# Graph network layer on one core: both ends of the last stage are reordered

### Which function is being tuned?

```python
N, E, F = (25000, 12500, 256)
feat = jnp.concatenate([x[dst], x[src], edge_attr], axis=1)
h = silu(feat @ w_full1.T + b_full1) @ w_full2.T + b_full2
score = sigmoid(_bn(h, gamma_int, beta_int))
m = silu(feat @ w_n1.T + b_n1) @ w_n2.T + b_n2
out = segment_sum(score * m, dst, num_segments=N)
r = relu(x + _bn(out, gamma_bn, beta_bn))
return _layernorm(x + r, axis=-1)
```

### What was edited?

In the second half of the last stage:

- TensorE multiplies two pieces of chunk 0 by the identity into a bank that nobody reads, after the last square of the first half.
- Chunk 1 has no identity products; VectorE adds all five rows of x instead of four.
- Chunk 0's variance, inverse and shift are computed before VectorE turns to chunk 1, ScalarE norms it before squaring chunk 1, and its store is issued right behind those squares.
- From chunk 3 of the order on, each store is issued on ScalarE's queue behind the norms of its own chunk and the next root, ahead of the squares, where it stood behind the squares.
- In positions END-2 and END-1 ScalarE norms one row and GpSimd four (three and two before); in END ScalarE norms two and VectorE three (ScalarE two, GpSimd one, VectorE two before). The root of END-1 stands between END's third and fourth square.

```diff
--- before.py
+++ after.py
@@ -1177,13 +1177,15 @@
                 if SEQ[q] == C:
                     return range(1), range(0), range(0)
                 if q == END:
-                    return range(2), range(2, 3), range(3, RJ)
+                    return range(2), range(0), range(2, RJ)
+                if q >= END - 2:
+                    return range(1), range(1, RJ), range(0)
                 return range(NA), range(NA, RJ), range(0)
 
             def put(eng, q):
                 c = SEQ[q]
                 eng.wait_ge(normed, q + 1)
-                eng.wait_ge(normed_pool, q + 1 - (q >= pos(C)))
+                eng.wait_ge(normed_pool, q + 1 - (q >= pos(C)) - (q == END))
                 if q == END:
                     eng.wait_ge(normed_dve, 1)
                 eng.dma_start(out[NMAIN:N, :] if c == C else out_v[:, c, :], home_x(c)).then_inc(out_first[c] if c < 2 else out_done, 16)
@@ -1274,6 +1276,11 @@
                             pe.wait_ge(t_kept, C)
                         for at, to in pieces:
                             pe.matmul(z[:, at:to], ident[:, :], xs[:, at:to], start=True, stop=False)
+                    if q == 0:
+
+                        pe.wait_ge(t_squared, MC * (C + 1))
+                        for at, to in pieces[:2]:
+                            pe.matmul(bank[:, DB, :], ident[:, :], xs[:, at:to], start=True, stop=True)
                     if c != LAST:
                         if q == 0:
                             pe.wait_ge(diag_ready, 1)
@@ -1286,7 +1293,7 @@
 
                                 pe.wait_ge(spread_ready, 1)
                                 pe.matmul(bank[:, MB, F:2 * F], ones[:, :], spread[:, :], start=True, stop=True).then_inc(spread_turned, 1)
-                        if not whole:
+                        if not whole and c != 1:
                             pe.matmul(z[0:n, row(0)], ident[0:n, 0:n], xs[:, row(0)], start=False, stop=False)
                     if q == 0:
                         pe.wait_ge(shift_ready, 1)
@@ -1302,7 +1309,7 @@
             def _(pool):
                 edges_pool(pool)
                 for q, c in enumerate(SEQ):
-                    if c == C:
+                    if c == C or q == END:
                         continue
                     pool.wait_ge(coef, q + 1)
                     for j in norm_rows(q)[1]:
@@ -1379,7 +1386,7 @@
                         dve.wait_ge(t_scaled, 1)
                         added_first, more = 0, xr[:, 1, :]
                     elif 0 < c < C:
-                        added_first, more = 1, xs
+                        added_first, more = int(c > 1), xs
                     if added_first < RJ:
                         w = slice(added_first * F, W)
                         dve.tensor_tensor(z[:, w], z[:, w], more[:, w], ALU.add).then_inc(x_added, 1)
@@ -1429,13 +1436,16 @@
                                              op0=ALU.mult, op1=ALU.mult).then_inc(coef, 1)
 
                 for q in range(END + 1):
-                    if q >= 2:
+                    if q >= 3:
                         invert(q - 2)
                         shift_of(q - 2)
-                    if q == 1:
-
+                    y_of(q, [] if q < 2 else variance_steps(q - 1))
+                    if q == 0:
                         dve.wait_ge(scale_turned, 1)
-                    y_of(q, [] if q == 0 else variance_steps(q - 1))
+                        for part in variance_steps(0):
+                            part()
+                        invert(0)
+                        shift_of(0)
                     if q == 2:
                         dve.tensor_copy(spread, bank[:, MB, F:2 * F]).then_inc(scale_ready, 1)
                 invert(END - 1)
@@ -1472,11 +1482,11 @@
                                        accum_out=square_sum[:, h, s:s + 1]).then_inc(t_squared, 1)
                 bn_std(act, n_var[:, :], n_var_ready, n_std_ready)
 
-                def squares(q):
+                def squares(q, js=None):
 
                     c = SEQ[q]
                     n, xs = parts(c), home_x(c)
-                    for j in range(rows(c)):
+                    for j in js or range(rows(c)):
                         i = rows_to(q) + j
                         act.wait_ge(y_ready, i + 1)
                         if i >= 2:
@@ -1496,14 +1506,22 @@
                         last = act.activation(y, y, ACT.Identity, bias=one(row_shift, q, j), scale=one(row_rstd, q, j))
                     last.then_inc(normed, 1)
 
-                for q in range(END + 1):
-                    if q >= 3:
-                        put(act, q - 3)
-                    if q >= 2:
-                        norm(q - 2)
-                    if q >= 1:
-                        root(q - 1)
+                squares(0)
+                root(0)
+                norm(0)
+                squares(1)
+                put(act, 0)
+                root(1)
+                squares(2)
+                for q in range(3, END):
+                    norm(q - 2)
+                    root(q - 1)
+                    put(act, q - 2)
                     squares(q)
+                norm(END - 2)
+                squares(END, range(3))
+                root(END - 1)
+                squares(END, range(3, RJ))
                 put(act, END - 2)
                 norm(END - 1)
                 root(END)
```

### What does the profiler show before the change?

How to read it: one execution, slowest core, us unless ns; L and a number is a source line. 1 busy time by engine, 2 the same in 40 slices (tenths; PEclk the granted TensorE clock), 3 DMA queues, 4 the chain that set the end, 5 groups by cost and what they waited for, 6 DMA issues and landing times.

```text
span 969.0 us, 15112 instructions
## 1 busy us (share of the span) xinstructions
PE 884.8 (91%) x4878; PEld 737.7 (76%) x4878; DVE 649.3 (67%) x1704; ACT 568.3 (59%) x1273; POOL 411.5 (42%) x438
## 2 busy tenths in 40 slices
PE   4999999999999999999999999999606889899993
PEld 3888888888888888887888888888606668787772
DVE  3455565665657566568777777767405997888996
ACT  3344445435443543535767766567215995998997
POOL 5754363445436345300566666666560001223222
PEclk9999999999999999999999999999857999999997
DMA  7998898899669669832587888776459984998995
GB/s 167 249 274 233 253 290 261 246 251 305 158 191 293 191 181 245 244 103 77 127 196 179 208 207 190 180 187 112 58 76 348 421 324 157 363 348 308 347 336 236
DMA packets 166054, 220.91 MB, mean 228 GB/s; under 512 B 63717, under 2 KB 128499, under 8 KB 165995
## 3 DMA queue, kind: packets, MB, share of 16 engines
q1 hardware_dynamic: 137128, 157.54, 51.5%
q0 software_dynamic: 23488, 38.42, 20.3%
q10 hardware_dynamic: 5378, 24.29, 6.1%
HBM read 130.43 MB, written 89.78 MB: 227 GB/s over the span
## 4 chain that ended last, share of the span: by engine, by line
PE 57%; DMA 20%; POOL 13%; issue 5%; DVE 2%; ACT 2%; SPq 0%; POOLq 0%; ACTq 0%; DVEq 0%
PE bank L924 32%; POOL node_table L467 12%; DMA node_table<-sums,cur 10%; PE bank L932 8%; PE bank L1283 7%; DMA rest<-node_table 5%; PE bank L906 4%; DMA rest<-in_x 3%; PE bank L1294 2%; PE bank L1256 1%; PE bank L1290 1%; POOL land L428 1%; DMA xr<-in_x 1%; DMA g<-in_src 1%; DMA out_rows<-xr 1%
## 5 line engine op out<-in xcount | busy, mean ns | idle before, releaser
L428 POOL DMA_INDIRECT land<-in_x,cur x196 | 191.2, 976 | 58.9 <-issue 52.1
L467 POOL DMA_INDIRECT node_table<-sums,cur x98 | 160.5, 1637 | 118.8 <-DMA node_table<-sums,cur 60.4
L668 DVE TENSOR_TENSOR x_lo<-bank,x_hi 128x512 fp32r<-128x512 f32 (+1 forms) x102 | 68.1, 669 | 92.4 <-ACT x L497 49.6
L924 PE MATMUL bank<-x_hi,w1h_hi 128*128 128x512 f32 (+1 forms) x300 | 122.1, 407 | 0.7 <-DVE x_lo L668 0.7
L924 PE MATMUL bank<-x_hi,w1m_hi 128*128 128x512 f32 (+1 forms) x300 | 122.4, 408 | 0.0
L493 ACT ACTIVATE x_hi<-bank 128x512 fp32r<-128x512 f32 (+1 forms) x102 | 59.3, 583 | 104.9 <-PE bank L906 104.9
L924 PE MATMUL bank<-x_lo,w1h_hi 128*128 128x512 f32 (+1 forms) x300 | 117.6, 392 | 0.0
L924 PE MATMUL bank<-x_hi,w1h_lo 128*128 128x512 f32 (+1 forms) x300 | 117.4, 391 | 0.0
L924 PE MATMUL bank<-x_hi,w1m_lo 128*128 128x512 f32 (+1 forms) x300 | 116.5, 388 | 0.0
L924 PE MATMUL bank<-x_lo,w1m_hi 128*128 128x512 f32 (+1 forms) x300 | 115.8, 386 | 0.0
L1283 PE MATMUL bank<-work,rest 128*128 128x128 f32 x680 | 86.4, 283 | 7.3 <-DMA rest<-in_x 4.1
(11 more groups left out here) (196 smaller groups left out, 2144.8 us busy)
## 6 DMA issues: line engine op xcount, KB each, us to landing
node_table<-zero SPq DMA_DIRECT2D x25, 1024.0 KB, 11.1
rest<-node_table SPq DMA_DIRECT2D x34, 640.0 KB, 11.2
rest<-in_x SPq DMA_DIRECT2D x32, 640.0 KB, 6.9
out_rows<-rest ACTq DMA_DIRECT2D x30, 640.0 KB
x_turned<-x SPq DMA_DIRECT2D x22, 768.0 KB, 4.4
x<-x_turned SPq DMA_DIRECT2D x22, 768.0 KB, 4.3
land<-in_edge_attr SPq DMA_DIRECT2D x96, 128.0 KB, 6.2
drow<-in_dst SPq DMA_DIRECT2D x48, 256.0 KB, 5.8
```

What stands on the lines that cost most here:

```text
L428: pool.indirect_dma_start(out=land[0:r, slot, kind, t, :], out_offset=None, in_=x, in_offset=bass.IndirectOffsetOnAxis(ap=cur[0:r, slot, k ...
L467: pool.indirect_dma_start(out=table, out_offset=bass.IndirectOffsetOnAxis(ap=cur2[0:r, g % 2, t:t + 1], axis=0), in_=sums[0:r, g % 2, t, : ...
L668: dve.tensor_tensor(x_hl[1][:, k, 0:n], bank[:, TURN + k % 2, 0:n], x_hl[0][:, k, 0:n].bitcast(F32), ALU.subtract).then_inc(lo_ready, 1)
L924: last = pe.matmul(bank[:, first + c, 0:n], w[wi][:, k, c * P:(c + 1) * P], x_hl[vi][:, k, 0:n], start=(k == 0 and j == 0), stop=(k == KC ...
```

### How long did it take before?

| | us |
|---|---|
| median of 3 executions | 973.89 |
| lowest and highest | 970.13, 980.68 |
| the profiled execution's own time | 970.78 |
| its span in the profile | 969.0 |

### What did the forecast say?

It took TensorE's 3.64 us per chunk as the last stage's pace, with ScalarE and VectorE nearly gapless and DMA soon full, so only the ends would move: 973.9 - 3.4 (ends) + 0.7 (rival) = 971.2 us, range 965.5 to 976.

### What happened to the run time?

Slower: a run takes 0.51% more time than it did.

| | us |
|---|---|
| changed kernel, median of 13 executions | 978.28 (976.12 to 983.04) |
| kernel before, median of 13 | 974.58 (968.81 to 980.68) |
| ratio to before | 1.0051, 95% interval 1.0029 to 1.0072 |
| the changed kernel's profiled execution: own time, span | 981.85, 980.1 |

The kernel became slower by half a per cent: 3.7 us between the medians, 5.0 by the ratio. The two spans differ by 11.1 us, but 5.2 us of that had arisen before the change acts: the first load of the last stage is issued at 728.26 us in one trace and at 733.44 in the other. Executions of one kernel scatter by 7 to 12 us, a part of it before the last stage, so traces are compared by stretches inside that stage.

What follows compares the result with a forecast made beforehand.

Steps and rivals of the forecast that it cites:

- one rival: Middle of last stage: store ahead of squares makes ScalarE wait 0.2 us in 37 chunks, 7.4 us; weighted 0.1.
- Front, spare products: Start of the stage's second half: two spare products fill TensorE's idle time and keep its clock up, minus 1.3 us.
- Front, chunk 1 without identity products: Chunk 1: dropping identity products saves 0.4 us, but chunk 2 then waits for its load; counted as nothing.
- Front, chunk 0 stored at once: Chunk 0: store issued about 4 us earlier while DMA engines have room, its buffer's reload sooner; minus 0.7 us.
- Tail: Last chunks: ScalarE sheds norms, last root about 1.8 us sooner, VectorE's third norm 0.45 us back; net minus 1.4 us.
- the sum of the other terms: Both ends of the second half: 1.3 (spare products) + 0.7 (chunk 0's store) + 1.4 (tail) = 3.4 us gained.

Runs made afterwards that it cites:

- the tail alone: Kernel before with only the new division of norms in the last positions and END-1's root between END's squares: 973.11 us, ratio 0.9989 (0.9958 to 1.002).

### Why was the prediction wrong?

The forecast was 971.2 us, 2.7 less than before, and the kernel came out 0.51% slower (1.0029 to 1.0072), at 978.28 us, outside the range that ended at 976.

**The main cause.** Of the change's parts one costs more than all others bring: each store stands on ScalarE's own queue behind the norms of its own chunk, ahead of the squares. The queue waits for the end of the last norm, then spends 0.34 us on issuing the store, and only then starts the next square. ScalarE does nothing for 0.37 us in 31 of the 36 chunks whose store was moved so. Where ScalarE waits for no other engine its work fills the chunk's 3.64 us already, so its period becomes 4.05 us. That part alone, put into the kernel before, took 987.2 us against 975.3 (ratio 1.0128, 1.0059 to 1.0198). With the stores put back behind the squares and the rest of the change kept, the loss was gone (975.1 us, 0.9997). With the same stores moved behind one square, at nearly the same moment, the kernel took 970.5 us (0.9948, 0.9918 to 0.9978). So what costs is that nothing runs on ScalarE beside the issue, and not the store's traffic. The wait for the norms has its part in it, since it keeps the issue from starting while they run; no run took it away alone. The changed kernel's trace shows it: the store's issue at 926.16, right behind the norm that ended at 926.13, and the next square at 926.61.

The Trainium skill states in "DMA: Bandwidth & Descriptors", section "Anatomy of one DMA", that a DMA's semaphore wait takes place on the sequencer that issues it, before dispatch. By that rule whatever stands behind the store on ScalarE's queue waits too, and the trace agrees, with 0.37 us idle 31 times.

**The step that failed.** The forecast counted nothing for the middle of the stage but a tenth of one rival. It saw the main cause as its strongest way to the other side (the store stands right behind its norms, ScalarE, without slack, waits about 0.2 us in each of 37 chunks, of which there are 36, 7.4 us, end near 978) and then took a tenth of it, 0.7 us. Both the weight and the piece were too small. The piece is the issue itself plus the start of the next instruction, 0.37 us, and the issue stood in the trace before with 0.34 us; it was hidden there beside a square. Nothing in the profile spoke for a tenth: from TensorE's first sum of a chunk to its last the changed kernel's trace has 157.0 us against 149.4, so 7.6 us where 0.7 were counted.

ScalarE was not without slack, though. It waited 13.7 us for VectorE in the kernel before and 7.3 in the changed one, so 5.2 of its 11.6 us of new idle time remained; the first squares behind the stores were 0.03 us slower, 0.9 us in all. TensorE, which works ahead, felt the loss only in places. Up to the fifteenth chunk its sums came as early as in the kernel before, and up to the 40 left-over rows in the middle it had lost 2.0 of the 7.6 us. At the next chunk it lost 1.7 more: there it idles in both kernels and its granted clock falls, but it idled 2.67 us in place of 2.05, and 20 products took 4.61 us in place of 3.94. Over four chunks it lost nothing, and 3.8 us over the 14 chunks before the last one. The rival's full price of 7.4 us would have come near this by luck: the piece was half of the real one, and no slack was taken off.

**Front, spare products: 1.3 us foretold, 1.6 us found.** Two products that nobody reads were to fill TensorE's idle time and keep its clock up. From the start of the first half's last square to the first chunk's sum it was 7.8 us before and 6.2 in the changed kernel. In the kernel before TensorE's granted clock had fallen to 0.50, the level of 1.2 GHz, after 2.03 us without products; with the spare ones it was 1.00. A window of the kernel before (the last three numbers are the granted clock, the DMA share and GB/s):

```profile
800.00:802.00 2.00, 2.00 (x10) 1.91 (x10) 0.42 (x2) 0.00 (x0) 0.00 (x0) 0.50 0.00 0
```

It is no gain in every execution: with the stores alone moved and no spare products, TensorE stood idle for the same 2.03 us and the clock stayed at 1.00, the 8 products took 1.16 us, and the stretch took 6.2 us as well. In the run with the tail alone it fell again (8 products in 1.80 us). That is two falls in three traces without spare products and none in three with them, one trace of each kernel. The Trainium skill says in "TensorE: Matmul & The Clock Gate", Part 1, that the number of slow products at a kernel's start varies from run to run; what varied here, in the middle of a kernel, is whether the clock fell. And the spare products secure only their own place: with the stores put back the clock fell at chunk 4, after TensorE had waited 1.38 us for a load (20 products in 3.82 us in place of 2.50), while after a wait of 1.24 us at the same chunk in the changed kernel it stayed at 1.00.

**Front, chunk 1 without identity products: nothing counted, nothing found.** Its sum came 0.4 us sooner and chunk 2 then waited for its load, as foretold.

**Front, chunk 0 stored at once: 0.7 us foretold, nothing found.** The store left 7.2 us after the first sum, before it was 12.3. It then ran beside the load of a chunk that TensorE needed: in the three traces with this early store the load of chunk 4 took 4.9 to 5.1 us, against 3.9 with the tail alone, and in the changed kernel the sum of chunk 4 came 16.4 us after the first one, before 15.3. By chunk 7 both kernels stood at 28.4 us. The early room in the DMA engines was worth nothing: each load there is issued only when a sum has freed its buffer (that of chunk 4 at 816.19 us, at the end of chunk 2's sum), so the store sent earlier, at 815.63 us, meets a load that TensorE waits for.

**Tail: 1.4 us foretold, 1.4 us found.** With the tail alone the last store's issue ended 7.7 us after TensorE's last products, against 9.1. In the changed kernel it was 9.3 us, since ScalarE brought its lag to the end; with the stores moved and the old tail it was 10.8, so the new tail gave 1.5 us there too. With the stores alone moved the part of the stage from the last square of its first half took 10.1 us more than before, with the whole change 6.0. Of the 4.1 us between them the part behind TensorE's last products has 1.7; the most of the rest is the further fall of the clock in the trace with the stores alone (2.3 us by chunk 7), which the changed kernel's trace does not have.

**What stays open.** Why the kernel with the stores put back and all else kept took 975.1 us and not 971 to 972. In its trace the part from the last square of the first half is 1.9 us shorter than before, where the sum of the other terms asks for 3.4; the slow products at chunk 4 (1.7 us) make up for that difference. The medians scatter by about 3 us either way, and no trace shows how often the clock falls in the other executions. The store behind one square is faster than the stores put back by 4.6 us in the medians and 3.0 us in the traces, of which 1.7 are again those slow products. That the earlier stores also ease later loads is possible: VectorE waits 6.4 us for TensorE's sums there and 10.6 with the stores put back, 3.1 of these 10.6 in one piece. No run isolates it.

### What carries over to other kernels?

In this kernel a store issued on ScalarE's queue cost next to nothing while a square already dispatched ran beside its issue. Right behind the results that it waited for, with the next work queued behind it, it cost its whole issue time once per turn, on an engine whose work filled the period. So try one short independent instruction between the producer and the store: here this turned a loss of 0.5% into a gain of 0.5%. When an engine's work fills the period, count the queue's own time in each place that the order of the program would lay bare, before giving it a weight.

### What did the runs show of the hardware?

On ScalarE the issue of a store of 640 KB takes 0.34 us. Behind the norms that it waits for, and ahead of the next square, it leaves a gap of 0.37 us, and the first square behind it takes 0.39 us instead of 0.36, so the period grew by 0.41 us. Beside one square of 0.37 us the same issue delayed the next square by only 0.07 us.

Ahead of the first chunk's products TensorE's granted clock fell after 2.03 us of idle time in two traces (8 products in 2.03 and 1.80 us) and stayed at 1.00 in a third with the same idle time (1.16 us). Among the first chunks, after waits for loads, it fell after 1.38 and 1.79 us (20 products in 3.82 and 3.87 us in place of 2.50) and stayed at 1.00 after 1.24 and 1.31 us in two other traces.
